# A DLRM tower: eleven features looked up by matmul, a ring for the gathered rows, and a deferred MLP

**Trace summary.** How to read it: one execution, slowest core, us unless ns; L and a number is a source line. 1 busy time by engine, 2 the same in 40 slices (tenths; PEclk the granted TensorE clock), 3 DMA queues, 4 the chain that set the end, 5 groups by cost and what they waited for, 6 DMA issues and landing times.

```text
span 383.2 us, 8100 instructions
## 1 busy us (share of the span) xinstructions
PE 335.0 (87%) x3328; PEld 283.2 (74%) x3328; DVE 187.4 (49%) x444; ACT 201.8 (53%) x260; POOL 259.3 (68%) x262
## 2 busy tenths in 40 slices
PE   0798997859899989979989797979989798988976
PEld 0676777748777768868878586968888687978865
DVE  0798973700487744033587572230578473314011
ACT  3387866714563756635461665735472655655201
POOL 5777777777777777777777777777777777730000
PEclk9999998999999999989999899999999899998989
DMA  7997355442255134622136215542226412340310
GB/s 155 254 255 191 118 191 152 116 132 53 54 122 157 49 76 131 159 83 58 50 92 171 74 48 148 117 129 56 50 60 148 126 49 65 90 122 2 90 38 1
DMA packets 46547, 40.56 MB, mean 106 GB/s; under 512 B 29815, under 2 KB 40559, under 8 KB 46512
## 3 DMA queue, kind: packets, MB, share of 16 engines
q1 hardware_dynamic: 38320, 23.26, 23.4%
q0 software_dynamic: 8192, 16.79, 17.1%
HBM read 34.28 MB, written 5.76 MB: 104 GB/s over the span
## 4 chain that ended last, share of the span: by engine, by line
PE 58%; DMA 16%; SPq 9%; POOL 5%; issue 5%; ACT 4%; DVE 2%; ACTq 0%; DVEq 0%
PE oh_ps L504 23%; PE dot_ps L522 15%; PE mlp_ps L543 11%; DMA dots_scratch<-dots 6%; POOL rows L327 5%; SPq L253 5%; PE mlp_ps L552 5%; PE tr_ps L488 4%; SPq L262 3%; DMA ids_bc<-ids_t_dram 3%; DMA zt<-dots_scratch 3%; ACT feat L352 2%; DMA rows<-tbl_dram,idx_sb 2%; ACT feat L360 1%; DMA dots_scratch<-rows 1%
## 5 line engine op out<-in xcount | busy, mean ns | idle before, releaser
L327 POOL DMA_INDIRECT rows<-tbl_dram,idx_sb x256 | 258.8, 1011 | 79.4 <-issue 75.6
L425 DVE TENSOR_SCALAR onehot<-ids_bc 125x512 fp32r<-125x512 int16 x320 | 125.3, 445 | 32.1 <-PE oh_ps L504 24.0
L504 PE MATMUL oh_ps<-onehot,table_hi 125*128 125x512 f32 x320 | 105.5, 411 | 20.2 <-DVE onehot L425 14.4
L504 PE MATMUL oh_ps<-onehot,table_lo 125*128 125x512 f32 x320 | 101.6, 399 | 0.0
L352 ACT ACTIVATE feat<-tr_ps 128x512 f32<-128x512 f32 x64 | 77.3, 1221 | 31.5 <-PE tr_ps L488 30.8
L504 PEld LDWEIGHTS oh_ps<-onehot,table_hi 125*128 125x128 f32 x320 | 59.3, 195 | 33.7 <-issue 12.9
L360 ACT ACTIVATE feat<-oh_ps 128x512 f32<-128x512 f32 x40 | 48.9, 1222 | 45.9 <-PE oh_ps L504 44.8
L504 PEld LDWEIGHTS oh_ps<-onehot,table_lo 125*128 125x128 f32 x320 | 62.1, 194 | 14.0
L522 PE MATMUL dot_ps<-feat 128*54 128x52 f32 x2048 | 61.0, 220 | 10.4 <-issue 5.0
L522 PEld LDWEIGHTS dot_ps<-feat 128*54 128x54 f32 x2048 | 57.8, 136 | 15.1 <-issue 7.6
L543 PE MATMUL mlp_ps<-zt,w_sb 117*128 117x256 f32 x224 | 54.1, 396 | 8.6 <-DMA zt<-dots_scratch 8.6
(11 more groups left out here) (24 smaller groups left out, 55.6 us busy)
## 6 DMA issues: line engine op xcount, KB each, us to landing
ids_bc<-ids_t_dram SPq DMA_DIRECT2D x40, 128.0 KB
dots_scratch<-dots SPq DMA_DIRECT2D x28, 175.5 KB
rows<-tbl_dram,idx_sb POOLq DMA_INDIRECT x256, 2.7
dots<-tbl_dram SPq DMA_DIRECT2D x5, 480.0 KB
zt<-dots_scratch SPq DMA_DIRECT2D x14, 117.0 KB
w_sb<-tbl_dram SPq DMA_DIRECT2D x3, 480.0 KB
dense_sb<-dense_f_dram SPq DMA_DIRECT2D x8, 128.0 KB
zt<-dense_t_dram SPq DMA_DIRECT2D x7, 128.0 KB
```

The costliest lines, as they stand in the source:

```text
L327: nc.gpsimd.indirect_dma_start(rows[:, g, t, :], None, tables[UNIT[u][k]], bass.IndirectOffsetOnAxis(ap=idx_sb[:, n % 2, g * TILES + t:g * ...
L425: last = nc.vector.tensor_scalar(onehot_part(m, part)[:, c, :], ids_bc[0:TP, m % IDSLOTS, :], float(part * PROWS + c), None, ALU.is_equal)
L504: last = nc.tensor.matmul(oh_ps[:, m % 2, :], table[0:TP, u, row * D:(row + 1) * D], onehot_part(m, part)[:, c, :], start=(table is table_ ...
```

**Timings so far.**

| what | value |
| --- | --- |
| median of 3 runs | 382.65 us (378.37 to 382.66) |
| profiled execution, its time | 384.98 us |
| its span in the trace | 383.2 us |
| PE busy with matmuls | 335.0 us (87%), 3328 matmuls |
| POOL busy | 259.3 us (68%) |
| ACT busy | 201.8 us (53%) |
| DVE busy | 187.4 us (49%) |
| mean granted PE clock | 0.969 of full speed |

**Reference program.**

```python
e = jnp.stack([tbl_0[ids[:, 0]], ..., tbl_25[ids[:, 25]]], axis=1)
sd = jnp.einsum('bfd,bd->bf', e, dense)
ss = jnp.einsum('bfd,bgd->bfg', e, e)
z = jnp.concatenate([dense, sd, ss[:, iu, ju], dense], axis=1)
h = jnp.maximum(z @ W_top1 + b_top1, 0.0)
h = jnp.maximum(h @ W_top2 + b_top2, 0.0)
y = h @ W_top3
```

**Patch.**

- `NO` goes from 10 to 11: one more 1000-row feature is looked up by matmul, and fifteen are gathered. A pair has 15 units of two gathered columns: seven of the first chunk, one that holds the odd feature of both chunks, and seven of the second chunk.
- `rows` becomes a ring of eight units, filled in the order of use; the ids of the gathers are loaded per pair and no longer per chunk.
- `zt` is doubled. The MLP of a pair's first chunk moves from the end of its own pair (`p`) to the next pair (`o`); the tail holds part of the MLP of chunk 5 (`k`), and that of chunks 6 and 7.
- SP stores the products of a pair's second chunk, then loads most of the remaining ids of the new pair, then reloads the products.
- In DVE's loop `layer3` and the one-hot parts change places accordingly.
- The SBUF scratch for the descriptors of GpSimd's DMAs is set to 4096 bytes per partition.

```diff
-NO = 10
+NO = 11
...
-UNITS = len(GATHERED) // 2
-UNIT = [GATHERED[2 * u:2 * u + 2] for u in range(UNITS)]
-NR = 2 * UNITS
+
+
+ALONE = len(GATHERED) // 2
+UNITS = 2 * ALONE + 1
+UNIT = [GATHERED[2 * u:2 * u + 2] for u in range(ALONE)]
+ODD = GATHERED[-1]
+RING = 8
...
-FIRST = ("i0 s0 i1 s1 l0 c0 i2 s2 a0 l1 c1 i3 s3 a1 l2 c2 i4 s4 a2 l3 c3 i5 s5 a3 l4 c4 s6 i6 a4 l5 c5 s7 i7 "
-         "l6 c6 s8 i8 a5 l7 c7 s9 i9 a6 l8 c8 l9 c9 a7 f e0 e1 j0 e2 e3 b0 j1 e4 e5 g j2 e6 e7 b1 j3 b2 j4 j5 b3 ")
-SECOND = "l0 l1 q4 o0 q5 o1 o2 q6 o3 o4 q7 d0 d1 d2 d3 a0 d4 d5 d6 c0 d7 c1 a1 "
-THEN = "l0 a0 l1 a1 d0 d1 d2 d3 d4 d5 d6 c0 d7 c1 "
-LOOK = ("a2 l2 c2 l3 c3 i6 a3 l4 c4 i7 a4 l5 c5 i8 l6 c6 i9 a5 l7 c7 a6 l8 c8 a7 f l9 c9 "
-        "e0 e1 e2 e3 b0 e4 e5 e6 e7 ")
-REST = "b1 m0 j0 m1 b2 g m2 j1 m3 b3 m4 j2 b4 p0 p1 j3 b5 p2 p3 j4 b6 p4 b7 j5 "
-REST_LAST = "b1 m0 m1 b2 g m2 m3 b3 m4 b4 b5 b6 b7 "
-TAIL = "d0 d1 d2 d3 d4 d5 d6 d7 o0 o1 o2 o3 o4 m0 m1 m2 m3 m4"
-ORDER = [FIRST, SECOND + LOOK + REST, THEN + LOOK + REST, THEN + LOOK + REST_LAST, TAIL]
+FIRST = ("i0 s0 i1 s1 l0 c0 i2 s2 r0 l1 c1 i3 s3 r1 l2 c2 i4 s4 r2 l3 c3 i5 s5 r3 l4 c4 s6 i6 r4 l5 c5 s7 i7 "
+         "l6 c6 s8 i8 r5 l7 c7 s9 i9 r6 l8 c8 s10 i10 r7 f l9 c9 r8 j0 l10 c10 e0 e1 e2 e3 r9 j1 e4 e5 g j2 e6 e7 "
+         "r10 j3 j4 r11 j5")
+SECOND = ("l0 q12 l1 q13 q14 d0 d1 d2 d3 d4 d5 d6 c0 d7 c1 o0 r0 o1 o2 r1 o3 r2 o4 "
+          "l2 c2 r3 i6 l3 c3 r4 i7 l4 c4 r5 i8 l5 c5 i9 l6 c6 r6 i10 l7 c7 r7 f l8 c8 r8 l9 c9 r9 l10 c10 r10 "
+          "j0 m0 g m1 e0 e1 r11 e2 e3 e4 e5 e6 e7 r12 m2 j1 m3 r13 j2 j3 m4 r14 j4 j5")
+LEAD = "l0 l1 r0 o0 o1 r1 d0 d1 d2 d3 d4 d5 d6 c0 d7 c1 r2 o2 r3 o3 o4 r4 "
+THIRD = (LEAD + "l2 c2 l3 c3 r5 i6 l4 c4 r6 i7 l5 c5 i8 r7 f l6 c6 i9 l7 c7 r8 i10 l8 c8 r9 l9 c9 l10 c10 r10 "
+         "j0 m0 g m1 r11 e0 e1 e2 e3 r12 e4 e5 e6 e7 r13 m2 j1 m3 r14 j2 j3 m4 j4 j5")
+LAST = (LEAD + "l2 c2 l3 c3 r5 i6 l4 c4 r6 i7 l5 c5 i8 r7 f l6 c6 i9 l7 c7 r8 i10 l8 c8 r9 l9 c9 r10 g l10 c10 r11 "
+        "m0 m1 r12 e0 e1 e2 e3 r13 e4 e5 e6 e7 r14")
+TAIL = "k2 d0 d1 d2 d3 d4 d5 d6 d7 k3 k4 o0 o1 o2 o3 o4 m0 m1 m2 m3 m4"
+ORDER = [FIRST, SECOND, THIRD, LAST, TAIL]
...
-        rows = sb("rows", [P, NR, TILES, D], fp32)
+        rows = sb("rows", [P, RING, 2, TILES, D], fp32)
...
-        idx_sb = sb("idx_sb", [P, 2, NR * TILES], i32)
+        idx_sb = sb("idx_sb", [P, 2, UNITS * 2 * TILES], i32)
         dots = sb("dots", [P, PACK * NJ * QS], fp32)
-        zt = sb("zt", [P, ZC + 1, CH], fp32)
+        zt = sb("zt", [P, 2, ZC + 1, CH], fp32)
...
+        def unit_view(i):
+
+            u = i % UNITS
+            if u == ALONE:
+                return feat[:, :, :, ODD + 1]
+            return feat_view(int(u > ALONE), UNIT[u % (ALONE + 1)])
+
+        def spare(a, b):
+
+            return feat[:, 0].rearrange("p b f -> p (b f)")[:, a:b]
...
-            def next_idx(n):
-                sp.wait_ge(transposed, (n + 1) * UNITS)
-                load_idx(n + 2)
-
-            def make_z(n):
-                z = z_of(n)
-                loaded = z_loaded if n < NCH - 1 else last_z_loaded
-
+            def store_products(n):
...
+            def make_z(n):
+                z = z_of(n)
+                loaded = z_loaded[n % 2]
+
+                if 1 < n < NCH - 1:
+                    sp.wait_ge(l1_done, N1 // P * (n - 1))
                 sp.dma_start(z[:, ZC, :], dense_t[n]).then_inc(loaded, DMA)
-
                 sp.wait_ge(dots_stored, Q * DMA * (n + 1))
...
+                    store_products(n - 1)
+                    for u in range(IDSLOTS, NO - 2):
+                        load_ids(NO * j + u)
                     make_z(n - 1)
-                    for u in range(IDSLOTS, NO):
+                    for u in range(NO - 2, NO):
                         load_ids(NO * j + u)
                 load_dense(n + 1)
                 if j < NPAIR - 1:
-                    next_idx(n)
                     for u in range(IDSLOTS):
                         load_ids(NO * (j + 1) + u)
+                store_products(n)
                 make_z(n)
                 if j < NPAIR - 1:
                     load_dense(n + 2)
-                    next_idx(n + 1)
+                if j < NPAIR - 2:
+                    load_idx(j + 2)
+            store_products(NCH - 1)
             make_z(NCH - 1)
...
-            for n in range(NCH):
-                pool.wait_ge(idx_loaded[n % 2], DMA * (n // 2 + 1))
-                for u in range(UNITS):
-                    if n:
-                        pool.wait_ge(transposed, (n - 1) * UNITS + u + 1)
-                    for k in range(2):
-                        g = 2 * u + k
-                        for t in range(TILES):
-                            nc.gpsimd.indirect_dma_start(
-                                rows[:, g, t, :], None, tables[UNIT[u][k]],
-                                bass.IndirectOffsetOnAxis(
-                                    ap=idx_sb[:, n % 2, g * TILES + t:g * TILES + t + 1], axis=0),
-                            ).then_inc(rows_loaded[u], DMA)
+            for i in range(NPAIR * UNITS):
+                j, u = divmod(i, UNITS)
+                if u == 0:
+                    pool.wait_ge(idx_loaded[j % 2], DMA * (j // 2 + 1))
+                if i >= RING:
+                    pool.wait_ge(transposed, i - RING + 1)
+                for k in range(2):
+                    f = ODD if u == ALONE else UNIT[u % (ALONE + 1)][k]
+                    for t in range(TILES):
+                        x = (2 * u + k) * TILES + t
+                        nc.gpsimd.indirect_dma_start(
+                            rows[:, i % RING, k, t, :], None, tables[f],
+                            bass.IndirectOffsetOnAxis(ap=idx_sb[:, j % 2, x:x + 1], axis=0),
+                        ).then_inc(rows_loaded[i % RING], DMA)
...
-                    for i in range(PLACES, 2 * PARTS):
+                    for i in range(PLACES, 2 * PARTS + PLACES):
                         make_part(NO * j + i // PARTS, i % PARTS)
-                    if j == 1:
-                        layer3(0)
                     dots_to_sbuf(n - 1)
-                    for i in range(2 * PARTS, NO * PARTS):
+                    layer3(n - 2)
+                    for i in range(2 * PARTS + PLACES, NO * PARTS):
                         make_part(NO * j + i // PARTS, i % PARTS)
-                dots_to_sbuf(n)
-                if j:
-                    layer3(n - 1)
                 if j < NPAIR - 1:
                     for i in range(PLACES):
                         make_part(NO * (j + 1) + i // PARTS, i % PARTS)
-                    if j:
-                        layer3(n)
+                dots_to_sbuf(n)
+                if 0 < j < NPAIR - 1:
+                    layer3(n - 1)
             dots_to_sbuf(NCH - 1)
-            layer3(NCH - 2)
-            layer3(NCH - 1)
+            for n in range(NCH - 3, NCH):
+                layer3(n)
...
-            def transposes(n, u):
-                i = n * UNITS + u
-                pe.wait_ge(rows_loaded[u], DMA * TILES * 2 * (n + 1))
+            def transposes(i):
+                pe.wait_ge(rows_loaded[i % RING], DMA * TILES * 2 * (i // RING + 1))
                 if i == 0:
                     pe.wait_ge(ident_made, 1)
                 if i >= 2:
                     pe.wait_ge(transposed_out, i - 1)
                 for k in range(2):
                     for t in range(TILES):
-                        last = nc.tensor.transpose(tr_ps[:, i % 2, k, t * P:(t + 1) * P], rows[:, 2 * u + k, t, :],
+                        last = nc.tensor.transpose(tr_ps[:, i % 2, k, t * P:(t + 1) * P], rows[:, i % RING, k, t, :],
...
+                        layer1(n - 3 + "kom".index(kind), x)
+                    if kind in "kom" and x == LAYER2:
+                        layer2(n - 3 + "kom".index(kind))
...
-    nc = bacc.Bacc("TRN2", target_bir_lowering=False, num_devices=1)
+    nc = bacc.Bacc("TRN2", target_bir_lowering=False, num_devices=1, dynamic_dma_scratch_size=4096)
...
+    def rows_of(n, fs):
+        return grouped(ids[n * CH:(n + 1) * CH, fs]).reshape(TILES, P, -1).transpose(1, 2, 0).reshape(P, -1)
+
+    idx = np.stack([np.concatenate([rows_of(n, GATHERED[:-1]), rows_of(n, [ODD]), rows_of(n + 1, [ODD]),
+                                    rows_of(n + 1, GATHERED[:-1])], 1) for n in range(0, NCH, 2)])
```

More of the change, by code:

```diff
@@ L128, in raw_table @@
         def raw_table(u):
[L130 to L133, removed]
+            if u < 3 or u >= 9:
+                return dots[:, u % 9 * RPP * D:(u % 9 + 1) * RPP * D]
+            if u in (3, 8):
+                return zt[:, u // 8].rearrange("p c b -> p (c b)")
             if u == 4:
@@ L146, in dlrm_tower @@
         ids_loaded = [sem(f"ids_loaded{s}") for s in range(IDSLOTS)]
-        rows_loaded = [sem(f"rows_loaded{u}") for u in range(UNITS)]
+        rows_loaded = [sem(f"rows_loaded{s}") for s in range(RING)]
         dense_loaded = sem("dense_loaded")
@@ L167, in dlrm_tower @@
```

(59 more changed lines are left out.)

**After the run.** Run time went down by 4.4%.

The changed kernel takes 365.1 us (median of 4 runs, 364.0 to 365.67) against 382.65 us before. The ratio is 0.9564, with a 95% interval of 0.9519 to 0.9608, so it is about 17 us faster.

A forecast was written before the change was run, and what follows sets the result against it. TensorE was taken to bound the kernel: 382.7 us, plus 12.1 us of net lookup work, minus 14.2 us of waits and 4 us of half-clock excess, gave about 377 us, with a range of 367 to 389 us.

The forecast's parts named there:

- That sixteen fewer gathers come off an engine nobody waits for: GpSimd: TensorE waits only 1.6 us on gathered rows, so removing sixteen gathers was given no gain in the forecast.
- The work of the lookup: TensorE: four more lookups at 3.65 us add 14.6 us, sixteen fewer transposes save 2.5 us; about 12 us more net.
- That TensorE bounds the kernel before: Whole kernel before: TensorE's matmuls are busy for 335.0 of 383.2 us and its list of waits is short.
- The waits given back: TensorE: the deferral removes 8.6 us of waits on reloaded products, earlier ids 5.6 us on evacuations; 14.2 us less.
- The mechanism given for the 5.6 us: ScalarE: with ids loaded earlier it no longer stands at an id load before an evacuation, which returns 5.6 us.
- The half clock: TensorE: fewer stops leave fewer matmuls at the halved clock, estimated at 4 us less.
- The way to a slower end: TensorE: waits only move and new lookups average 5.2 us, giving about 401 us; slower by over 2% had chance 0.13.
- The tail: End of the kernel: more MLP work is left over, but it fills the last round trip; no time of its own given.

**Why the prediction was wrong.**

The prediction was 377 us, with a range of 367 to 389; the time is 365.1 us. The direction was right and the size was too small.

**The main cause.** Two limits lay within a few microseconds of each other, TensorE with its stops and GpSimd's gathers at 1.32 us each, and the change lowered both. The new order of the work, the deferral above all, took away TensorE's stops: with the deferral undone (the MLP of chunks 2 and 4 back at the end of their own pair, and the steps beside it as that order needs) the changed kernel took 387.4 us instead of 365.1. The eleventh lookup took sixteen gathers away: with the new order but ten lookups and 256 gathers the kernel took 384.3 us, and the same without the gathers of one feature (240; its transposes read the rows of the feature beside it) took 362.2 us. Each half by itself gained nothing: the lookup in the old order came to 391.6 us, the new order with the old gathers to 384.3 us, against 382.65 us before.

**That sixteen fewer gathers come off an engine nobody waits for**, and so are worth nothing, is the step that failed. It read a wait list of the kernel before (1.6 us on rows) as if it held for the kernel after. GpSimd issued gathers until 338.4 us of 383.2, almost without a wait of its own. A TensorE order that gets ahead of that pace has to wait for rows. In the new order with 256 gathers TensorE waits 28.0 us for them, and the chain of work that ended last goes through GpSimd for 55% of the span, against 5% before; without sixteen of the gathers the same order is 22 us faster. In the kernel after, with 240, TensorE still waits 8.4 us, and GpSimd has 20% of the chain.

**What that did to the sum.** The prediction had 0 for the gathers, 18.2 us less for the new order (14.2 us of waits and 4 us of half clock) and 12.1 us more for the lookup. Taken one after the other, the runs go from 382.65 us to 384.3 with the new order, to 362.2 with sixteen gathers fewer, and to 365.1 with the lookup. The new order and the gathers together give 20.4 us, near the 18.2 that the prediction had for the order alone; that is luck, since the order alone gave nothing. The lookup is the term that was mis-sized: it cost 3 us and not 12.1, which is 9 of the 12 us that the prediction missed by.

**The work of the lookup**, 12.1 us net with the removed transposes, was right as a count: a lookup takes 3.65 us in both traces. As a price it was too high, because in the new order with ten lookups and 240 gathers TensorE does not set the end. There GpSimd's last gather starts at 317.4 us, TensorE waits for its rows until 320.2 us, and 38.6 us of work follow. Between the traces of that kernel and of the changed one TensorE's busy time grows by 11.8 us (325.4 to 337.2), but its idle time falls by 6.9 us (33.4 to 26.5), 4.3 us of it waits on rows: a good part of the work went where TensorE would have waited.

**That TensorE bounds the kernel before** was nearly right. With sixteen gathers left out of the kernel before in the same way, the time fell by 0.9 to 3.0%, less than the 21 us (5.5%) that GpSimd saves; the runs spread from 375.1 to 385.8 us, so even this is not far from the noise.

**The waits given back** were put at 14.2 us, 8.6 us on reloaded products and 5.6 us of lookups that wait for ScalarE's copies. Both did go whole, and TensorE's idle time fell by 21.7 us (48.2 to 26.5). Of that, 14.8 us came with the new order and the fewer gathers (48.2 to 33.4), the rest with the eleventh lookup. The sum left out the small stops, most of which went too: dot products that waited 5.0 us for issue, 7.2 us more on ScalarE's copies, 2.1 us on the last reload. The kernel before has eighteen stops behind 96 us, 23.7 us together; the changed kernel has one, of 0.5 us. Against that stand 6.8 us more on rows.

**The mechanism given for the 5.6 us,** that the ids are loaded earlier and ScalarE no longer stands at an id load before a copy, was half right. ScalarE's waits at the id loads fell from 22.7 to 4.6 us, but with the loads put back behind the reload they are 6.2 us and the kernel took 365.2 us, the same. What else in the new order took them away is not shown.

**The half clock** was put at 4 us. TensorE's work should have risen by 12.1 us and its busy time rose by 2.2 us, so about 10 us came back. By the granted clock, taken as a mix of its two levels (1.2 and 2.4 GHz), about 7 us of that can be estimated: a mean of 0.969 over 383.2 us is 23.8 us at the lower level, where half the time is lost, 11.9 us; 0.986 over 363.7 us is 10.2 us, 5.1 us lost. Behind 96 us the changed kernel spent none there; between 86 and 96 us it lost more than the kernel before (a clock of 0.66 against 0.90). The rest of the 10 us is not traced. Behind some stops the trace shows the lower level: matmuls of 512 columns start 427 ns apart at 215 us in the kernel before, behind a stop of 2.2 us, and 228 ns apart from 218 us on. The Trainium skill, "TensorE: Matmul & The Clock Gate", section "Wait — 56ns, not 53.3ns?", gives 426.7 ns and 215.7 ns from start to start of back-to-back matmuls of that size; the trace agrees on the first and is 12 ns slower on the second.

**The way to a slower end,** 401 us, was priced with new lookups at 5.2 us each, and rested on a misreading. The 5.2 us divide the busy times of two groups, the matmuls with the high and with the low table part, and their records overlap. At full speed eight pairs of matmuls of 0.62 us make 5.0 us by that count while the lookup lasts 3.65 us, so there never was 1.5 us of excess per lookup. The Trainium skill, "Perfetto Trace Analysis", section "Tensor Engine Instruction (MATMUL, LD_WEIGHTS)", says that the end of a matmul is estimated from its size. No run here shows how the ends are made; the trace shows that pairs listed with 0.62 us start every 0.46 us.

**The tail** was right: more MLP work is left for the end, and it fills the time of the last store and reload of products. The wait for the last reload, 2.1 us before and 3.7 us with the deferral undone, does not occur in the changed kernel.

Open: what the ring, the doubled `zt` and the new place of `layer3` are worth by themselves was not tried. Nor is it shown where the old order gains its 3 to 12 us from fewer gathers.

**What to carry to other kernels.**

Before calling an engine free, compare the time at which its last instruction ends, and its pace, with the end that you forecast, and not only with the waits of today: an engine that works almost without a wait until 338 of 383 us is a limit just behind the first one. Two parts of a change that each gain nothing alone may gain 17 us together, so price them together, as the larger of two paces; and work that is added to an engine costs its full time only where that engine sets the pace (12 us of TensorE's work cost 3 us here). Count the cost of a matmul from its spacing in the chain or the timeline (3.65 us per lookup), not from a group's busy time (5.2 us).

**What was not expected of the hardware.**

The gathers run at the same pace before and after: a median of 947 ns each and about 0.3 us between them, although the changed kernel sets the descriptor scratch to 4096 bytes per partition. The list of GpSimd's waits after has 71.6 us of issue and only 1.2 us on buffers:

```profile
POOL rows L349 <- issue: 71.6, 235, 0.3
...
POOL rows L349 <- PE tr_ps L501: 1.2, 4, 0.3
```

And TensorE's short stops can cost more than the stops: undoing the deferral added 16.7 us of idle time and 5.4 us of busy time for the same matmuls. The mean granted clock fell from 0.986 to 0.973; taken as a mix of two levels, that is an estimated 5.3 us more lost (10.4 against 5.1). It is not so behind every stop: sixteen matmuls of the first layer took 6.66 us behind a stop of 3.67 us and 3.73 us behind one of 2.50 us.
